# Attention scores and maxima from two float32r parts in two row halves of TensorE, with the parts kept on chip

## The diff under test

- q and k are split into two float32r parts instead of three bfloat16 parts. The four products of parts stack along 32 rows of contraction, 33 with the row that pads the maximum's place for the max units and 35 with the two parts of the maximum for the scores.
- Heads lie in pairs: one in rows 0 to 63 of the stack, one in rows 64 to 127. Each matmul uses the rows of one side. The order of issue alternates one half of a max unit with one score tile, which are of opposite sides.
- The parts stay in SBUF (`halves`). A group's stack is loaded from there by 24 transfers of 16 rows in place of 9 of 24 rows from DRAM. The maxima of half a group take two transfers in place of one. The SyncE program is unrolled instead of looped.
- The first group's stack is built without a transfer: x is copied into spread columns, turned by TensorE, and split by ScalarE and VectorE. The turning and splitting of x for the other groups, and the turning of the feed-forward weights, move between the first max units. Group 1's stack is loaded after the first maxima have been stored.

The diff, cut to its core:

```diff
-    PARTS = 3
-    MAX_ROW = P - PARTS
+    PARTS = 2
+    ROWS = D * PARTS * PARTS
+    SIDE = P // 2
+    MAX_K = ROWS + 1
+    SCORE_K = MAX_K + PARTS
+    SETS = GH // 2
+    ORDER = [(1, 0), (1, 1), (0, 0), (0, 1)]
...
+    def max_unit_at(e):
+        half, within = e // (GUNITS // 2), e % (GUNITS // 2)
+        return half * HS2 + within % (2 * HS2) // 2, within % 2, within // (2 * HS2)
+    def max_column(tile, side, st):
+        return (side * SETS + st) * HS2 + tile % HS2
...
-        q_parts_dram = nc.dram_tensor("q_parts", (B, PARTS, D, 2, H, HALF), BF16).ap()
-        k_parts_dram = nc.dram_tensor("k_parts", (B, PARTS, D, H, T), BF16).ap()
...
+        q_stack = sb("q_stack", [P, BUF, 2, SETS, HALF], F32R)
+        k_stack = sb("k_stack", [P, BUF, SETS, T], F32R)
...
+        FIRST_ROWS = [(1, 0, 0), (1, 0, 1), (0, 0, 0), (1, 1, 0), (1, 1, 1), (0, 1, 0), (0, 0, 1), (0, 1, 1)]
...
+        def channel_parts(n, index, side, st):
+            first = n % GPB * GH * D + head_of(side, st) * D
+            return halves[first:first + D, index, :, :]
...
             def load_stack(n, buf):
-                for a in range(PARTS):
-                    load_k_rows(n, buf, a, stack_landed[buf])
-                    for half in range(2):
-                        load_q_rows(n, buf, a, half, stack_landed[buf])
+                index = n // GPB * 2
+                for st in range(SETS):
+                    for side in range(2):
+                        for part in range(PARTS):
+                            first = side * SIDE + part * D * PARTS
+                            rows = slice(first, first + D * PARTS)
+                            sp.dma_start(k_stack[rows, buf, st, :].bitcast(F32), channel_parts(n, index + 1, side, st))                                .then_inc(stack_landed[buf], 16)
+                            for half in range(2):
+                                q_part = channel_parts(n, index, side, st)[:, part, half * HALF:(half + 1) * HALF]
+                                sp.dma_start(q_stack[rows, buf, half, st, :].bitcast(F32),
+                                             q_part.unsqueeze(1).to_broadcast([D, PARTS, HALF])).then_inc(stack_landed[buf], 16)
             def store_max_rows(half, buf):
-                sp.dma_start(q_stack[MAX_ROW:P, buf, half].rearrange("p h t -> p (h t)"),
-                             max_turned[:, half, :]).then_inc(max_row_landed[half], 16)
-            sp.wait_ge(first_parts, 2)
-            store_part(0, 0, 0, half_stored[0], halves=(0,))
-            sp.wait_ge(first_parts, 3)
-            store_part(0, 1, 0, k_stored[0])
...
-            for a in range(PARTS):
-                sp.wait_ge(k_stored[a], 16)
-                load_k_rows(0, 0, a, first_half_landed)
-                if a == 1:
-                    sp.wait_ge(half_stored[0], PARTS * 16)
-                    load_q_rows(0, 0, 0, 0, first_half_landed)
-            for a in range(1, PARTS):
-                load_q_rows(0, 0, a, 0, first_half_landed)
...
-            load_stack(1, 1)
-            for part, made, before in ((0, first_parts, ROW1), (1, second_parts, ROW1), (2, pool_third_parts, 0)):
-                for which in (1, 0):
-                    sp.wait_ge(made, before + 2 - which)
-                    store_part(1, which, part, parts_stored[1])
+                for side in range(2):
+                    first = side * SIDE + MAX_K
+                    sp.dma_start(q_stack[first:first + PARTS, buf, half, :, :].rearrange("r s t -> r (s t)").bitcast(F32),
+                                 max_turned[side * HALF_MAXES:(side + 1) * HALF_MAXES, half, :]).then_inc(max_row_landed[half], 16)
...
             sp.wait_ge(ring_drained, 1)
             store_max_rows(0, 0)
-            sp.wait_ge(parts_stored[1], 9 * 16)
+            sp.wait_ge(rows_set, len(FIRST_ROWS))
+            for side in range(2):
+                first = side * SIDE + ROWS
+                for rows, stack in ((1, q_stack), (1 + PARTS, k_stack)):
+                    made = stack[first:first + rows].rearrange("r b h s t -> r b (h s t)" if rows == 1 else "r b s t -> r b (s t)").bitcast(F32)
+                    sp.dma_start(made[:, 1:BUF, :], made[:, 0:1, :].to_broadcast([rows, BUF - 1, 2 * T])).then_inc(fixed_rows_landed, 16)
+            sp.wait_ge(upper_taken, 2)
+            sp.wait_ge(lower_taken, 2)
+            load_stack(1, 1)
...
+            for n in range(NG):
+                group(n, n % BUF, load=n + 2 < NG, last=n == NG - 1)
...
+            for st in range(SETS):
+                mm = nc.tensor.matmul(scale_ps[:, st, :], ident_spread[:, st, :], columns[:, 0:2], start=True, stop=True)
+            mm.then_inc(scales_spread, 1)
+            for st in range(SETS):
+                for half in range(2):
+                    pe.wait_ge(x_spread_set, PARTS * (2 * st + half + 1))
+                    for t in range(HS2):
+                        tr = nc.tensor.transpose(spread_bank(st, half)[:, t * P:(t + 1) * P],
+                                                 x_spread[:, st, half * HS2 + t, :], ident[:, :])
+                    tr.then_inc(rows_spread, 1)
...
+            def turn_x(b):
+                pe.wait_ge(rows_set, len(FIRST_ROWS) if b else len(FIRST_ROWS) - 1)
+                for half in range(2):
+                    pe.wait_ge(x_landed[2 * b + half], 16)
+                    for t in range(HS2):
+                        tr = nc.tensor.transpose(ring_ps[:, 2 * b + half, t * P:(t + 1) * P],
+                                                 x_sb[:, NT * b + half * HS2 + t, :], ident[:, :])
                     tr.then_inc(x_turned, 1)
...
-            def max_unit(e, buf):
-                tile, h = e // GH, e % GH
-                for half in range(2):
-                    mm = nc.tensor.matmul(max_ps[:, e % 2, half, :],
-                                          q_stack[0:MAX_ROW, buf, tile // HS2, h, tile % HS2 * P:(tile % HS2 + 1) * P],
-                                          k_stack[0:MAX_ROW, buf, h, half * HALF:(half + 1) * HALF],
-                                          start=True, stop=True)
-                mm.then_inc(rows_ready, 1)
+            def turn_w():
+                pe.wait_ge(w_landed, 3 * 16)
+                pe.wait_ge(x_scaled, 2)
+                pe.wait_ge(upper_taken, 2)
+                for i in range(3):
+                    tr = nc.tensor.transpose(ring_ps[:, 0, i * P:(i + 1) * P], w_sb[:, i, :], ident[:, :])
+                tr.then_inc(w_turned, 1)
+            def max_half(e, buf, half):
+                tile, side, st = max_unit_at(e)
+                rows = slice(side * SIDE, side * SIDE + MAX_K)
+                mm = nc.tensor.matmul(max_ps[:, e % 2, half, :], q_stack[rows, buf, tile // HS2, st, tile % HS2 * P:(tile % HS2 + 1) * P],
+                                      k_stack[rows, buf, st, half * HALF:(half + 1) * HALF], start=True, stop=True)
+                if half == 1:
+                    mm.then_inc(rows_ready, 1)
             def turn_max(half, rank):
-                nc.tensor.transpose(ring_ps[:, slot(rank), 0:P // 2].bitcast(BF16),
-                                    max_parts[:, half, :, :].rearrange("p a r -> p (a r)"), ident_bf[:, :])\
-                    .then_inc(ring_filled, 1)
+                nc.tensor.transpose(ring_ps[:, slot(rank), 0:P], max_parts[:, half, :], ident[:, :]).then_inc(ring_filled, 1)
             def score_tile(n, u, j, first, last):
-                half, tile, h = u // (GH * HS), (u // GH) % NT, u % GH
+                half, tile = u // (GH * HS), (u // GH) % NT
+                side, st = ORDER[u % GH]
+                rows = slice(side * SIDE, side * SIDE + SCORE_K)
                 if not (first and u < RING - 1):
                     pe.wait_ge(ring_drained, fill_rank(n, u, last) - (RING - 1))
                 nc.tensor.matmul(ring_ps[:, slot(fill_rank(0, u, last)), :],
-                                 k_stack[:, j % BUF, h, tile * P:(tile + 1) * P],
-                                 q_stack[:, j % BUF, half, h, :],
+                                 k_stack[rows, j % BUF, st, tile * P:(tile + 1) * P],
+                                 q_stack[rows, j % BUF, half, st, :],
                                  start=True, stop=True).then_inc(ring_filled, 1)
...
+                        units = range(GH * s + 2 * part, GH * s + 2 * (part + 1))
+                        if ahead < STEPS:
+                            e, buf = UNITS * ahead + part, j % BUF
+                            pe.wait_ge(max_taken, GUNITS * n + e - 1)
+                        elif not last:
+                            e, buf = UNITS * (ahead - STEPS) + part, (j + 1) % BUF
+                            if e == 0 and first:
+                                pe.wait_ge(fixed_rows_landed, 4 * 16)
+                            if e == 0:
+                                pe.wait_ge(stack_landed[buf], loads_counted(buf, next_loads))
```

(160 more changed lines are left out.)

180 lines of the change are left out of this document (77 added, 103 removed).

## The program it belongs to

```python
x = inputs.reshape(B, T, NUM_HEADS, HEAD_DIM).transpose(0, 2, 1, 3)
q = x * rotation_params[None, :, None, :]
k = x * entangle_params[None, :, None, :]
v = x
attn_scores = jnp.einsum('bhid,bhjd->bhij', q, k) * scale
attn_weights = jax.nn.softmax(attn_scores, axis=-1)
out = jnp.einsum('bhij,bhjd->bhid', attn_weights, v)
...
x = _layernorm(x + attention(x))
x = _layernorm(x + ffn(x))
```

## The kernel as it stood

| what | value |
|---|---|
| median time of 3 runs | 447.06 us (446.32 to 450.38) |
| the profiled execution, its span | 447.4 us |
| PE busy | 406.0 us (91%) |
| DVE busy | 356.7 us (80%) |
| ACT busy | 298.5 us (67%) |
| POOL busy | 50.6 us (11%) |
| PE in the chain that ended last | 83% |
| mean DMA rate | 35 GB/s |
| granted PE clock, tenths, by slice | 9 (90% or more) in 39 of 40 slices, 8 and 6 near the end |

### One profiled run, no edit

One profiled execution on the slowest core, in us unless ns is written; L12 is line 12 of the kernel. 1 busy time (PEld: TensorE's weight loads), 2 busy tenths in 40 slices (PEclk: granted clock), 3 DMA queues, 4 the chain that ended last, 5 costly groups with the idle time before them and its releaser, 6 DMA issues.

```text
span 447.4 us, 7379 instructions
## 1 busy us (share of the span) xinstructions
PE 406.0 (91%) x2197; PEld 130.3 (29%) x2237; DVE 356.7 (80%) x420; ACT 298.5 (67%) x584; POOL 50.6 (11%) x106
## 2 busy tenths in 40 slices
PE   4088999999999999999969999999999999999854
PEld 3011222222222232322212222222222232445423
DVE  5399888888888888888856888888888888797766
ACT  5400577777777777777747777777777777666671
POOL 9900010001000100000000100010001000012321
PEclk9999999999999999999998999999999999999986
DMA  5536300021002100110012000300000000000020
GB/s 147 149 91 216 98 11 3 0 72 37 3 0 67 42 2 1 54 55 1 1 48 66 1 2 3 105 3 0 3 0 3 1 1 2 0 3 1 1 70 25
DMA packets 10997, 15.57 MB, mean 35 GB/s; under 512 B 2448, under 2 KB 8464, under 8 KB 10384
## 3 DMA queue, kind: packets, MB, share of 16 engines
q1 hardware_dynamic: 10960, 15.08, 11.4%
HBM read 10.68 MB, written 4.19 MB: 33 GB/s over the span
## 4 chain that ended last, share of the span: by engine, by line
PE 83%; DVE 7%; issue 3%; DMA 2%; ACT 2%; SPq 2%; POOL 0%; POOLq 0%; ACTq 0%; DVEq 0%
PE ring_ps L432 27%; PE ring_ps L421 25%; PE max_ps L403 25%; DVE neg_max L789 2%; PE max_ps L451 1%; ACT probs L718 1%; DMA q_stack<-q_parts 1%; DMA columns<-in_L_ffn_mu_k_dram 1%; PE max_ps L475 1%; PE max_ps L483 1%; PE ring_ps L411 1%; DMA q_stack<-max_turned 1%; SPq L281 0%; PE ring_ps L475 0%; DVE qk_parts L876 0%
## 5 line engine op out<-in xcount | busy, mean ns | idle before, releaser
L789 DVE TENSOR_REDUCE neg_max<-max_ps 128x1 f32<-128x1024 f32 x256 | 301.6, 1219 | 69.2 <-PE max_ps L403 69.2
L718 ACT ACTIVATE probs<-ring_ps 128x512 f32<-128x512 f32 x512 | 267.9, 604 | 89.1 <-PE ring_ps L421 79.7
L403 PE MATMUL max_ps<-k_stack,q_stack 125*128 125x512 bf16 x512 | 163.6, 403 | 15.5 <-DMA q_stack<-q_parts 11.9
L421 PE MATMUL ring_ps<-q_stack,k_stack 128*128 128x512 bf16 x472 | 148.1, 384 | 6.9 <-issue 4.8
L432 PE MATMUL ring_ps<-probs,v_aug 128*32 128x512 f32 x1024 | 137.0, 607 | 0.1
L421 PEld LDWEIGHTS ring_ps<-q_stack,k_stack 128*128 128x128 bf16 x512 | 40.3, 97 | 149.9 <-ACT probs L718 124.9
L403 PEld LDWEIGHTS max_ps<-k_stack,q_stack 125*128 125x128 bf16 x512 | 49.1, 100 | 71.4 <-DVE neg_max L789 21.1
L1013 POOL TENSOR_TENSOR max_parts<-neg_max,no_max 128x16 bf16<-128x16 f32 x16 | 3.5, 220 | 345.1 <-DVE neg_max L789 345.1
L432 PEld LDWEIGHTS ring_ps<-probs,v_aug 128*32 128x32 f32 x1024 | 20.2, 108 | 52.5 <-ACT probs L718 45.2
L664 ACT ACTIVATE max_turned<-ring_ps 48x128 bf16<-48x128 bf16 x16 | 4.3, 270 | 37.2 <-PE ring_ps L411 37.2
L1055 POOL TENSOR_TENSOR rstd<-var_eps,minus_half 128x4 f32<-128x4 f32 (+1 forms) x10 | 9.0, 899 | 37.3 <-DVE var_eps L846 37.3
(11 more groups left out here) (72 smaller groups left out, 123.5 us busy)
## 6 DMA issues: line engine op xcount, KB each, us to landing
k_stack<-k_parts SPq DMA_DIRECT2D x24, 192.0 KB
q_stack<-q_parts SPq DMA_DIRECT2D x48, 96.0 KB
q_parts<-qk_parts SPq DMA_DIRECT2D x10, 128.0 KB, 3.4
k_parts<-qk_parts SPq DMA_DIRECT2D x5, 256.0 KB, 3.2
x_sb<-in_L_attn_inputs_dram SPq DMA_DIRECT2D x4, 256.0 KB, 3.6
out_dram<-o_sb SPq DMA_DIRECT2D x3, 256.0 KB, 2.2
q_stack<-max_turned SPq DMA_DIRECT2D x16, 12.0 KB
out_dram<-o_sb SPq DMA_DIRECT2D x2, 128.0 KB, 1.8
```

The costliest lines, as they stand in the source:

```text
L403: mm = nc.tensor.matmul(max_ps[:, e % 2, half, :], q_stack[0:MAX_ROW, buf, tile // HS2, h, tile % HS2 * P:(tile % HS2 + 1) * P], k_stack[0 ...
L421: nc.tensor.matmul(ring_ps[:, slot(fill_rank(0, u, last)), :], k_stack[:, j % BUF, h, tile * P:(tile + 1) * P], q_stack[:, j % BUF, half, ...
L718: nc.scalar.activation(probs[:, s % 2, h, :], ring_ps[:, slot(fill_rank(0, u, last)), :], ACT.Exp, scale=SCALE).then_inc(ring_drained, 1)
L789: nc.vector.tensor_reduce(neg_max[:, tile // (NT // 2), column:column + 1], max_ps[:, e % 2, :, :].rearrange("p k t -> p (k t)"), AX.X, AL ...
```

## On the chip

Slower: a run takes 37.4% more time than it did.

The changed kernel takes 616.21 us (615.06 to 629.1, four runs) where the kernel before takes 448.69 in the same comparison: 1.374 times as long, 95% interval 1.369 to 1.380. The forecast was 416 us.

What follows compares the result with a forecast made beforehand. The prediction took VectorE to bound the changed step at about 2.45 us. It summed 447 + 7 (group 1 later) - 28 (groups 1 to 6) - 6 (last group and tail) = 420, leaned to 416 for shorter issues, range 394 to 449.

Steps and rivals of the forecast that it cites:

- TensorE's time for a step: In each step, float32r matmuls as fast as bfloat16 and overlapping in opposite halves: TensorE needs about 1.9 us.
- VectorE bound the step at 2.45: In each step, VectorE, no longer TensorE, sets the length: about 2.45 us, 0.38 less than before.
- its way to the slow side: Float32r at half rate with overlap, 455 us; half rate without overlap, far over 500; slower by over 1% had 0.16.
- 28: Gain in groups 1 to 6: six times 16 x 0.38 is 36, less stalls of 5 and 3 of margin.
- the 5 us of stalls: SyncE queue brings the second half's maxima late, about 1 us a group, 5 in all.
- 7 later: Group 1 starts near 100 us, not 93.4, through SyncE queue waits in group 0: 7 us added.
- 7 and 12 us of stall: In group 0, group 1's stack lands near 60 us, wanted at 53; second half's maxima come 12 us late.
- the forecast had 8: At the start, the first group skips DRAM, bringing the first maxima forward by about 8 us.

## Looking back

### Why the prediction was wrong

**The main cause.** The changed kernel is slow because TensorE stays at 1.2 GHz for 547 of its 613 us. Its score and max matmuls contract over 35 and 33 rows where those of before used 128 and 125. With 64 and 62 rows in the same places, the added rows zeros in q, the kernel took 461 us in place of 616, and its step 2.6 us in place of 4.07; in a stretch of that run at 1.2 GHz the step was 4.08. The other way round, the kernel before with its bfloat16 matmuls cut to 35 and 33 rows took 750 us in place of 448. So neither float32r nor the use of halves makes the clock stay low: in these two kernels, few rows do, in either type. That is shown from both sides. Where the limit between 35 and 64 rows lies, and whether the rows of one matmul or of both halves together count, was not tried.

**The step that failed.** The forecast took TensorE's time for a step as 0.8 + 1.06 = 1.9 us: four overlapping pairs of float32r matmuls at the 0.20 us of a bfloat16 one, and the weighing at its old 1.06. Both durations were read at 2.4 GHz and carried over as if the clock did not depend on the work. Measured in the change, the four pairs take 2.21 us and the weighing 1.86 until the next step begins. That is 4.07 of TensorE's work with no idle time in it, where the forecast had VectorE bound the step at 2.45. A smaller part of the miss is not the clock's: the pair that follows matmuls over all 128 rows is 0.34 us ahead of the next and not 0.23, seen at the high clock in the run that had a burst of 24 full-height matmuls put before the first group. The weighing alone, reordered and otherwise untouched, costs 0.87 us more in each of 112 steps, 97 us in groups 0 to 6. The forecast named slower float32r and missing overlap as its way to the slow side; neither is what happened, and its chance of 0.16 for slower stood on them. No rival of the forecast had the clock in it.

**What of the mechanism was right.** Float32r at these shapes takes the columns as fast as bfloat16: at the high clock, with 62 and 64 rows, a pair starts together and its two matmuls last 0.39 us each, the bfloat16 one of before 0.38. With 33 and 35 rows they last 0.38 to 0.39 too, in the three microseconds of high clock that the burst gave. Two in opposite halves do overlap: eight matmuls of 512 elements in 2.2 us at 1.2 GHz, where one after another they would take 8 x 0.43 = 3.4. The Trainium skill has this in TensorEngine Tiling (Array Packing), Key Properties: different tiles load and multiply in parallel. The trace agrees: in the step shown three of the four pairs start 0 to 4 ns apart, the fourth 39. At the high clock VectorE does nearly bound the step: 2.35 us of reductions in 2.60, and 0.25 us of wait for TensorE before a reduction; the forecast of 2.45 was 0.15 too short.

**Why even the high clock does not make it faster.** With 62 and 64 rows the kernel still took 1.030 times the time of before. By the first weighing of each group, groups 1 to 6 then last 261.6 us in place of 278.0, 16 us gained where the forecast had 28: the step gained 0.22 us (2.83 to 2.62, medians) in place of 0.38, while the 5 us of stalls that the forecast set against it hardly show. The start loses 22: group 1 begins at 120.7 us in place of 99.0, where the forecast had 7 later. The SyncE queue issues group 1's 24 transfers at 0.67 us and more each only after the first maxima are stored, and TensorE stands still for most of two steps of 17.5 and 12.5 us where a step is 2.7. This was forecast as 7 and 12 us of stall; it came to 15 and 10, some of it owed to the larger copies of fixed rows in that kernel, which began the loads at 50.5 us in place of 47.0. The clock fell in both stalls and was low for a while behind them (64.1 to 77.8 us and 88.0 to 98.2). The last group and the tail lose another 8.4 us (78.9 in place of 70.5). There a score over one half of the rows stands between groups of four matmuls over all 128. First the kernel before, then the one with 62 and 64 rows:

```profile
410.33 0.38 PE L421 MATMUL ring_ps<-q_stack,k_stack 128*128 128x512 bf16 x1
...
410.99 0.38 PE L421 MATMUL ring_ps<-q_stack,k_stack 128*128 128x512 bf16 x1
```

```profile
415.51 0.50 PE L404 MATMUL ring_ps<-q_stack,k_stack 64*128 64x512 f32 x1
415.94 0.66 PE L435 MATMUL max_ps<-ident,attn_T 128*128 128x128 f32 x4
...
416.52 0.50 PE L404 MATMUL ring_ps<-q_stack,k_stack 64*128 64x512 f32 x1
```

A score and the four matmuls behind it took 0.66 us before and take 1.01 here, 1.07 where the four are the feed-forward layer's. The trace has 19 such rounds, and 19 times 0.35 to 0.41 is about 7 us, an estimate of most of the 8.4. That the queue and these rounds are the cause is read from the trace; no run took them away.

**The start.** Building the first group's stack on chip brings the first maxima from 21.3 to 11.6 us, 9.7 earlier, where the forecast had 8. Only 3.3 of it is left when the first group starts: the first weighing is at 49.4 us in place of 52.7. The turning and splitting of x now stand between the max units in the chain of waits; that they used up the rest was not tested.

**The low clock at the start, and a busy TensorE that stays at it.** The granted clock rises in the kernel before at 50.65 us, after TensorE has issued 125- and 128-row matmuls without a gap from 47.8 us on. The Trainium skill, TensorE: Matmul & The Clock Gate, What's actually happening, says that the default state is throttled and that activity releases it. The trace agrees that the low level is where this kernel starts. It does not agree that a TensorE at work without a pause is enough: the kernel before with 33 and 35 rows has it busy 619.97 of the 620 us from 60 to 680, at the low level.

### What to carry to other kernels

When a change makes TensorE's matmuls shorter in rows, take none of the old durations over without asking whether the new work still gets the high clock: here it did not, and work that was not touched became slower by 0.87 us a step. Check the level by the duration of an instruction that the change leaves alone, not by the printed clock alone; where the trace has no record before the first rise, the page prints full clock. If spare rows are at hand, zeros in them are cheap: 62 and 64 rows in place of 33 and 35 cost no time that can be seen in the step (4.08 us against 4.07, both at 1.2 GHz) and gave 155 us.

### What the runs showed of the hardware

- TensorE busy 96% of the span, and at 1.2 GHz until 685 us: 750 us with bfloat16 matmuls of 33 and 35 rows and a weighing over 128 rows and 32 columns. A high busy share does not show that the clock is high.
- Rows that hold zeros on one side count: with 29 more rows a side, zeros in q and ones in k, the clock was high from 98.2 to 248.4 us, where with 33 and 35 rows it was low until 547.
- A high clock won by a burst did not last: with 24 full-height matmuls before work of 33 and 35 rows the records show it from 47.7 to 54.5 us, and 0.50 for the next 525 us. Whether the rows or two pauses of 0.4 us brought the fall is open.
- The trace of a kernel that starts cold prints full clock until its first record: 1.00 beside weighing matmuls of 1060 ns, which last 592 to 617 at the high clock.
- A full-height matmul put among matmuls of opposite halves costs more than itself: two of them, 0.43 us each, made a step at 1.2 GHz 2.32 us longer, and the pair around each no longer starts together.
- A 64-row score put between 128-row matmuls at 2.4 GHz made a round of five 1.01 to 1.07 us where a 128-row score made it 0.66.
